# A state scan: two of three du*B products are formed on ScalarE with time on the partitions and turned back by TensorE

### What is the reference?

```
def step(s, inp):
    d_t, B_t, C_t, u_t = inp
    dA = jnp.exp(d_t[..., None] * A)
    dBu = d_t[..., None] * B_t[:, None, :] * u_t[..., None]
    s = s * dA + dBu
    y = jnp.einsum('bds,bs->bd', s, C_t)
    return (s, y)
...
y = ys.swapaxes(0, 1) + u * D
y = y * jax.nn.silu(z)
out = jnp.einsum('bld,ed->ble', y, out_proj_w)
return out + x
```

### Which lines change?

For a "turned" scan, two of each three from the seventh on, the product du*B is made on ScalarE in a layout with time on the partitions: du is turned once for each block by TensorE and copied to SBUF, the rows of B are turned once, and eight 128 x 128 activations with a scale for each partition form the product. TensorE turns these eight pieces into the scan's PSUM slot. For the other scans the broadcast and the product on VectorE stay. The gates move to GpSimd, C is held in a ring of 8 rows instead of 16, decay has three buffers, and all loops are unrolled. The B rows are stored beside those of C.

```
+    def turned(n):
+        b, i = n // NIT, n % NIT
+        return i % 3 != 0 and (b > 0 or i >= FIRST_TURNED)
...
+    jobs = []
+    for b in range(BATCH):
+        for i in range(NIT):
+            if b == 0 and i == 2:
+                jobs.append(("rows", 0))
+            if b == 0 and i in (3, 4):
+                jobs.append(("du", i - 3))
+            if b and i == 8:
+                jobs.append(("out", b - 1))
+            if b + 1 < BATCH and i in (20, 26):
+                jobs.append(("du", (b + 1) * NBLK + (i == 26)))
+            jobs.append(("scan", b * NIT + i))
+    jobs.append(("out", BATCH - 1))
+    slot_of = {job: j % SLOTS for j, job in enumerate(jobs)}
+    place = {job: j + 1 for j, job in enumerate(jobs)}
...
+                def turn_back(n):
+                    slot, z = slot_of["scan", n], z_of[n]
+                    pe.wait_ge(s_dub, z + 1)
+                    for q in range(TT):
+                        mm = pe.transpose(p_b[:, slot, q * P:(q + 1) * P], dub_t[:, z % 2, q], ident[:])
+                    mm.then_inc(s_b, 1)
...
+                def turn_du(k):
+                    b, blk, slot = k // NBLK, k % NBLK, slot_of["du", k]
+                    for q in range(TT):
+                        mm = pe.transpose(p_b[:, slot, q * P:(q + 1) * P], du[:, b, blk, q * P:(q + 1) * P], ident[:])
+                    mm.then_inc(s_b, 1)
...
+                for j, (kind, n) in enumerate(jobs):
...
+                    free(j)
...
+                    else:
+                        if turned(n):
+                            turn_back(n)
+                        else:
+                            broadcast(n)
+                        if n >= AHEAD:
+                            accumulate(n - AHEAD)
...
+                def make_decay(n):
+                    b, blk, s = n // NIT, n % NIT // STATE, n % STATE
+                    if n >= DECAYS:
+                        act.wait_ge(s_scan, n - DECAYS + 1)
+                    act.activation(decay[:, n % DECAYS], delta[:, b, blk], ACT.Exp,
+                                   scale=a_neg[:, blk, s:s + 1]).then_inc(s_dec, 1)
+
+                def times_b_turned(n):
+                    b, blk, s, z = n // NIT, n % NIT // STATE, n % STATE, z_of[n]
+                    if z >= 2:
+                        before = next(m for m in z_of if z_of[m] == z - 2)
+                        act.wait_ge(s_b, place["scan", before])
+                    act.wait_ge(s_bt, 1)
+                    act.wait_ge(s_dut, b * NBLK + blk + 1)
+                    for q in range(TT):
+                        ins = act.activation(dub_t[:, z % 2, q], du_t[:, b % 2, blk, q], ACT.Copy, scale=b_t[:, b, q, s:s + 1])
+                    ins.then_inc(s_dub, 1)
...
+                    elif kind == "scan":
+                        make_decay(n)
+                        if n + AHEAD < SCANS and turned(n + AHEAD):
+                            times_b_turned(n + AHEAD)
...
+                times_b(0)
+                for n in range(SCANS):
+                    if n + 1 < SCANS and not turned(n + 1):
+                        times_b(n + 1)
+                    scan(n)
+                    if n % NIT == 7 and n > NIT:
+                        add(n // NIT - 1)
+                    if n >= STATE and n % STATE == 1:
+                        skip(n // STATE - 1)
...
+                for n in range(SCANS):
+                    pool.wait_ge(s_scan, n + 1)
+                    pool.wait_ge(s_c[n % CRING], (n // CRING + 1) * 16)
+                    if n >= SLOTS:
+                        pool.wait_ge(s_acc, n - SLOTS + 1)
+                    pool.tensor_tensor(hc[:, n % SLOTS], h[:, n % SLOTS], c_bc[:, n % CRING], ALU.mult).then_inc(s_hc, 1)
+                    if n >= STATE and n % STATE == 2:
+                        gate(n // STATE - 1)
```

More of the change, by code:

```diff
@@ L183, in _ @@
                         sp.wait_ge(s_crow, chunk + 1)
-                        sp.dma_start(scratch["c"][chunk // CPB, :, half * CH:(half + 1) * CH],
-                                     crow[16:32, chunk % 2]).then_inc(s_stc[chunk % 2], 16)
+                        sp.dma_start(scratch["bc"][chunk // CPB, :, half * CH:(half + 1) * CH],
+                                     crow[:, chunk % 2]).then_inc(s_stc[chunk % 2], 16)
                 sp.wait_ge(s_const, 16 * (1 + len(SCAN_CONSTANTS)))
@@ L389, in mamba_scan @@
     NIT = NBLK * STATE
+    SCANS = BATCH * NIT
     SLOTS = 3
-    OUT = SLOTS - 1
+    DECAYS = 3
+    CRING = 8
+    TT = SEQ // P
+    FIRST_TURNED = 6
+    AHEAD = 3
+    def turned(n):
[16 more added lines that the diff above has]
+    place = {job: j + 1 for j, job in enumerate(jobs)}
+    z_of = {n: z for z, n in enumerate(n for n in range(SCANS) if turned(n))}
     with Phase(nc, "scan") as ph:
@@ L399, in mamba_scan @@
         w_out = const["out_proj"]
-        c_bc = ph.sb("c_bc", [P, STATE, SEQ])
-        decay = ph.sb("decay", [P, 2, SEQ])
+        c_bc = ph.sb("c_bc", [P, CRING, SEQ])
+        rows_b = c_bc[0:STATE, CRING // 2:CRING // 2 + BATCH]
+        decay = ph.sb("decay", [P, DECAYS, SEQ])
         h = ph.sb("h", [P, SLOTS, SEQ])
@@ L405, in mamba_scan @@
         zs = ph.sb("zs", [P, NBLK, SEQ])
+        b_t = ph.sb("b_t", [P, BATCH, TT, STATE])
+        du_t = ph.sb("du_t", [P, 2, NBLK, TT, P])
+        dub_t = ph.sb("dub_t", [P, 2, TT, P])
         y1 = u
@@ L410, in mamba_scan @@
         s_a = ph.sem("a_ready")
-        s_c = [ph.sem(f"c_loaded{i}") for i in range(STATE)]
+        s_c = [ph.sem(f"c_loaded{i}") for i in range(CRING)]
+        s_rows = ph.sem("b_rows_loaded")
         s_uz = ph.sem("u_zs_loaded")
-        s_b = ph.sem("b_broadcast")
+        s_b = ph.sem("slot_filled")
+        s_bt = ph.sem("b_turned_copied")
+        s_dut = ph.sem("du_turned_copied")
+        s_dub = ph.sem("dub_made")
         s_dec = ph.sem("decay_ready")
@@ L420, in mamba_scan @@
         s_y = ph.sem("y_gated")
-        s_o = ph.sem("out_proj_done")
         s_x = ph.sem("residual_added")
-        hold = ph.sem("wait_passed")
+        broadcasts = [0]
+        for n in range(SCANS):
+            broadcasts.append(broadcasts[-1] + (not turned(n)))
         with ph.block() as block:
@@ L428, in _, with c_row @@
             def _(sp):
[L429 to L433, removed]
+                def c_row(n):
+                    b, s, r = n // NIT, n % STATE, n % CRING
+                    if n >= CRING:
+                        sp.wait_ge(s_hc, n - CRING + 1)
+                    elif r >= CRING // 2:
+                        sp.wait_ge(s_b, place["rows", 0])
+                    sp.dma_start(c_bc[:, r], scratch["bc"][b, STATE + s:STATE + s + 1, :].to_broadcast([P, SEQ])).then_inc(s_c[r], 16)
@@ L434, in _, with u_and_z @@
+                def u_and_z(b):
                     if b:
-                        sp.wait_ge(s_o, b)
+                        sp.wait_ge(s_b, place["out", b - 1])
                     sp.dma_start(u[:], scratch["u"][b]).then_inc(s_uz, 16)
                     sp.dma_start(zs[:], scratch["zs"][b]).then_inc(s_uz, 16)
[L439 to L459, removed]
+                sp.dma_start(rows_b, scratch["bc"][:, 0:STATE, :].rearrange("b s t -> s b t")).then_inc(s_rows, 16)
+                for n in range(SCANS):
+                    c_row(n)
+                    if n % NIT == 14:
+                        u_and_z(n // NIT)
             @block.tensor
             def _(pe):
[L463 to L467, removed]
-                    for c in range(CPB):
-                        mm = pe.matmul(p_b[:, i % SLOTS, c * CH:(c + 1) * CH], sel[:, i % STATE],
-                                       bc_split[:, bass.ds(b * SEQ + c * CH, CH)], start=True, stop=True)
+                def free(j):
+                    if j >= SLOTS:
+                        kind, n = jobs[j - SLOTS]
+                        if kind == "scan":
+                            pe.wait_ge(s_scan, n + 1)
+                        elif kind == "du":
+                            pe.wait_ge(s_dut, n + 1)
+                        elif kind == "rows":
+                            pe.wait_ge(s_bt, 1)
+                        else:
+                            pe.wait_ge(s_x, n + 1)
@@ new lines, in broadcast @@
+                def broadcast(n):
+                    b, s, slot = n // NIT, n % STATE, slot_of["scan", n]
+                    for c in range(CPB):
+                        mm = pe.matmul(p_b[:, slot, c * CH:(c + 1) * CH], sel[:, s],
+                                       bc_split[:, b * SEQ + c * CH:b * SEQ + (c + 1) * CH], start=True, stop=True)
+                    mm.then_inc(s_b, 1)
[5 more added lines that the diff above has]
+                    mm.then_inc(s_b, 1)
@@ new lines, in turn_rows @@
+                def turn_rows():
+                    slot = slot_of["rows", 0]
+                    pe.wait_ge(s_rows, 16)
+                    for b in range(BATCH):
+                        for q in range(TT):
```

(111 more changed lines are left out.)

### What did one profiled run look like?

The page is one execution under the profiler, slowest core; times in us unless marked ns, Lnnn a source line. Parts: engine busy times, 40 slices in busy tenths (PEclk is TensorE's granted clock), DMA queues, the critical chain, the costliest instruction groups (busy, mean ns, idle before and its releaser), DMA issues. The chain is left out here.

```text
span 2094.5 us, 25887 instructions
## 1 busy us (share of the span) xinstructions
PE 1576.4 (75%) x9291; PEld 860.4 (41%) x9291; DVE 1485.0 (71%) x1836; ACT 1040.1 (50%) x1617; POOL 495.9 (24%) x340
## 2 busy tenths in 40 slices
PE   5656777767777328599547888888888759999997
PEld 2222222222223313399223333333332337888886
DVE  4877999999994664276238878778776247776665
ACT  5763323233332002143234667767767527887886
POOL 0224666576661006500730000000000000000000
PEclk9977999999998558799767999999999869999999
DMA  2115231404103001154418110111110004111100
GB/s 96 63 62 212 73 128 40 156 14 152 40 0 105 30 0 55 59 151 136 53 29 253 51 33 22 28 32 29 21 33 2 1 8 175 62 51 41 51 21 41
DMA packets 79039, 136.56 MB, mean 65 GB/s; under 512 B 13963, under 2 KB 43916, under 8 KB 77772
## 3 DMA queue, kind: packets, MB, share of 16 engines
q1 hardware_dynamic: 72788, 126.32, 19.0%
q0 software_dynamic: 6144, 8.82, 2.2%
HBM read 96.47 MB, written 38.14 MB: 64 GB/s over the span
## 5 line engine op out<-in xcount | busy, mean ns | idle before, releaser
L1657 ACT ACTIVATE attn_prob<-attn_p_s 128x512 f32<-128x512 f32 (+3 forms) x768 | 334.2, 489 | 174.2 <-PE attn_p_s L1525 101.9
L1721 DVE TENSOR_REDUCE attn_mx<-attn_p_m 128x2 f32<-128x1024 f32 (+2 forms) x320 | 345.3, 1114 | 75.9 <-PE attn_p_m L1553 40.2
L450 PE MATMUL scan_p_y<-scan_hc,main_ident 128*128 128x512 f32 x512 | 265.2, 642 | 113.3 <-POOL scan_hc L590 101.5
L590 POOL TENSOR_TENSOR scan_hc<-scan_h,scan_c_bc 128x1024 f32<-128x1024 f32 x128 | 304.6, 2381 | 162.2 <-DVE scan_h L550 162.2
L512 ACT ACTIVATE scan_decay<-mamba_delta,scan_a_neg 128x1024 f32 (+1 forms) x128 | 147.0, 1149 | 311.5 <-DVE scan_h L550 311.5
L550 DVE TENSOR_TENSOR_SCAN scan_h<-scan_decay,scan_p_b 128x1024 f32<-128x1024 f32 x128 | 291.1, 2277 | 0.0
L2060 DVE TENSOR_TENSOR experts_gl<-experts_g,experts_gh 128x1024 fp32r<-128x1024 f32 x128 | 156.5, 1223 | 102.7 <-ACT experts_gh L2038 102.6
L450 PEld LDWEIGHTS scan_p_y<-scan_hc,main_ident 128*128 128x128 f32 x512 | 92.8, 198 | 238.3 <-POOL scan_hc L590 155.6
L2034 ACT ACTIVATE experts_g<-experts_p_h,later_b 128x1024 f32<-128x1024 f32 x128 | 143.4, 1120 | 70.8 <-PE experts_p_h L2006 70.8
L1572 PE MATMUL attn_p_s<-attn_qs,attn_ks 51*128 51x512 bf16 (+3 forms) x768 | 130.0, 335 | 62.4 <-ACT attn_prob L1657 61.4
L542 DVE TENSOR_TENSOR scan_p_b<-mamba_du,scan_p_b 128x1024 f32<-128x1024 f32 x128 | 154.6, 1211 | 15.1 <-PE scan_p_b L469 15.0
(11 more groups left out here) (283 smaller groups left out, 2770.7 us busy)
## 6 DMA issues: line engine op xcount, KB each, us to landing
scan_c_bc<-c_scratch SPq DMA_DIRECT2D x64, 512.0 KB, 3.6
experts_share<-wt_scratch SPq DMA_DIRECT2D x32, 512.0 KB, 3.7
kx_scratch<-attn_parts SPq DMA_DIRECT2D x24, 256.0 KB, 6.0
qx_scratch<-attn_parts SPq DMA_DIRECT2D x24, 256.0 KB, 5.9
attn_ks<-kx_scratch SPq DMA_DIRECT2D x32, 192.0 KB, 4.0
attn_qs<-qx_scratch SPq DMA_DIRECT2D x64, 96.0 KB, 4.1
slots_scratch<-router_zeros SPq DMA_DIRECT2D x10, 512.0 KB
experts_xr<-slots_scratch SPq DMA_DIRECT2D x16, 320.0 KB, 3.2
```

Source lines behind the costliest of these rows:

```text
L450: mm = pe.matmul(p_y[:, c * CH:(c + 1) * CH], ident[:], hc[:, i % SLOTS, c * CH:(c + 1) * CH], start=(s == 0), stop=(s == STATE - 1))
L590: pool.tensor_tensor(hc[:, i % SLOTS], h[:, i % SLOTS], c_bc[:, s], ALU.mult).then_inc(s_hc, 1)
L1657: act.activation(prob[:, n % RING, h, 0:CH - q0], p_s[:, e % 3, 0:CH - q0], ACT.Exp, scale=SCALE).then_inc(s_exp, 1)
L1721: dve.tensor_reduce(mx[:, c, :, pairs[0]:pairs[0] + n, qt:qt + 1], p_m[:, x, :, 0:n * wd].rearrange("p g (h w) -> p g h w", h=n), AX.X, AL ...
```

### How fast was the old version?

| What | Value |
|---|---|
| Profiled execution | 2096.5 us, span 2094.5 us |
| First and last scan start | 175.7 us, 633.3 us |
| Two scans in a row in the middle start at | 499.67 us, 502.98 us |
| Busy in 400 to 500 us | VectorE 96.14, TensorE 72.41, GpSimd 63.66, ScalarE 31.03 us |
| Granted TensorE clock there | 0.95 of full speed |
| One broadcast matmul of B (two for each scan) | 399 ns mean |

### What was expected?

Four nearly level engines (VectorE 365 us, TensorE about 355, ScalarE about 340, GpSimd 324) plus 25 to 30 us of mutual waits gave a scan stage of some 393 us, 64 us less: 2035 us, between 2008 and 2066 us.

### Did it help?

New time over old: 0.9747, so faster.

The kernel after the change takes 2045.5 us (median of four runs, 2040.7 to 2047.5), the kernel before beside it 2097.9 us. The ratio is 0.9747, 95% interval 0.9728 to 0.9766: 52 us faster. The forecast was 2035 us, between 2008 and 2066 us.

What follows compares the result with a forecast made beforehand.

Steps and rivals of the forecast that it cites:

- The prices of the single pieces of new work: Scan stage, ScalarE and TensorE: eight scaled copies take 2.4 us, eight turns some 1.1 us.
- each further scaled copy: ScalarE in the scan stage: a further 128x128 copy adds about 0.30 us, eight of them 2.4 us.
- the eight turns on TensorE: TensorE in the scan stage: four turns take 0.65 us, so eight take some 1.1 us.
- some 340 us of work for ScalarE: ScalarE in the scan stage: 128 decays of at most 1.15 us and 80 x 2.4 us, about 340 us.
- The 355 us for TensorE: TensorE in the scan stage: sums at 1.98 us, turns at 1.1 us, remaining broadcasts and projections, about 355 us.
- VectorE's own share: VectorE in the scan stage: 128 x 2.28 + 48 x 1.21 us and some 15 us of skips and adds, 365 us.
- The step that failed: Scan stage: four nearly level engines, three slots and ten-odd extra jobs add 25 to 30 us of mutual waits.
- The two sizes: Scan stage: VectorE's remaining work, 365 us, and the mutual waits, 25 to 30 us.
- 393 us: Scan stage from first scan to last: some 393 us, 64 us less, all on the path to the end.
- the way to a slower kernel: ScalarE in the scan stage: copies that do not overlap make 9.7 us for three scans; slower had chance 0.04.
- The 2110 us: Whole kernel if copies do not overlap, 3.2 us for each scan, with waits for the turned slot in series.

### Why was the prediction right in time and sign, and wrong about the waits?

The main cause of the gain is that 80 of the 128 products leave VectorE, which set the pace. In the scan stage VectorE's work fell from 446.7 to 347.9 us and the stage, from the first scan's start to the last one's end, from 459.9 to 400.8 us. With the products put back on VectorE, nothing turned, and the rest of the change kept (unrolled loops, gates on GpSimd, a third decay buffer, eight rows of C) the stage took 444.9 us and the kernel 2086.0 us, against 2104.7 us for the kernel before on the same chip. So 15.0 of the 59.1 us come from the rest, and 44.1 us from the products. Of the 15.0 us the gates are probably the greater part: VectorE's work fell by 12.7 us, and seven gates had cost it 12.26 us.

- The prices of the single pieces of new work were right. The prediction took 0.30 us for each further scaled copy of 128x128 on ScalarE from four copies elsewhere in the kernel; eight take 2.44 us. The Trainium skill, "ScalarE: Activation LUTs", section "What ACT_TABLE_LOAD costs", states that an activation with one pointer operand takes about 280 ns + 0.833 ns for each element, and that neighbours overlap by about 93 ns; for 128 elements that makes an estimate of 387 ns alone and 294 ns in a row. The trace agrees, with 389 ns for one and 2.44 us for eight. For the eight turns on TensorE it took 1.1 us; they take 1.04 us. It forecast some 340 us of work for ScalarE, 355 for TensorE and 324 for GpSimd; measured from the first scan's start to the last one's end are 331, 351 and 312 us. The 355 us for TensorE do not follow from the terms given: 128 sums at 1.98 us and 80 products at 1.1 us make 341 us, and two matmuls of 0.399 us for each of the 48 broadcasts make 38 us more, ahead of the projections. These are whole records, which overlap in a row: two broadcast matmuls behind each other took 0.59 us.
- VectorE's own share was put too high: 365 us, as a sum of whole records. They overlap by about 0.1 us, so three scans take 6.63 us and not 6.83. Between the first scan's start and the last one's, the stretch that was forecast, VectorE was busy 345.6 us. Of the 19 us too much about 7 are work that lies outside this stretch (two products ahead of it; the last scan, the last skip and the last add behind it), and about 12 are overlap.
- The step that failed is the one on the waits. The prediction said that four engines would be nearly level, and that with three slots and the extra jobs they would hold each other up for 25 to 30 us; that size had no working behind it. VectorE's idle time from the first scan's start to the last one's end was 52.9 us. About half of it, 24.8 us, was no general lack of slack but one closed chain, which the prediction left out. By it three scans took 8.36 us: scan, its product with C on GpSimd, the sum of that on TensorE, the broadcast of B that TensorE's program has behind this sum, the product on VectorE, the next scan. Nothing in the data ties the broadcast to the sum. With the broadcast put ahead of the sum, and nothing else changed, three scans took 7.66 us, the stage 374.7 instead of 400.8 us and the kernel 2016.9 us, and VectorE's idle time fell to 28.2 us. With half of ScalarE's copies left out instead, the stage stayed at 400.6 us. The Trainium skill, "PSUM — Partial Sum Buffer", section "Engine vs sequencer instructions", states that matmuls start and complete in program order. The trace agrees: the broadcast's slot was free at 217.4 us, and the broadcast still came after the sum that began at 217.70 us. That the 28.2 us which remained are near the 25 to 30 us of the forecast does not confirm its reason: 8.6 of them stand ahead of the third to sixth product, before any scan is turned, and 8.4 ahead of three additions of the residual, which wait for the output projection.
- The two sizes erred in opposite ways, 19 us too much work and about 25 us too little waiting, so that 393 us were forecast from the first scan's start to the last one's and 398.5 us measured (179.1 to 577.6). That the time came within 11 us of the forecast is in part luck.
- The prediction named as the way to a slower kernel that the copies on ScalarE would not overlap, which would make 9.7 us for three scans, and a time of 2110 us. The 2110 us do not follow: 9.7 us for three scans is less than the 9.93 us (3 x 3.31) of the kernel before, and the waits that were to be added had no size. The copies do overlap: decays and copies for three scans take 7.80 us in a row when nothing holds ScalarE up.

### What carries over to other kernels?

When work is moved off the engine that sets the pace and all engines come out nearly level, adding up their busy times is not enough: follow one period of the loop from a row back to itself, through every engine's program order, and see whether that chain is longer than the fullest engine. A fill that waits only for a free slot belongs ahead of a sum that waits for fresh data; here the place of the broadcast in one engine's program was worth 26 us of a 400 us stage. Such an order can stand in a program at little cost: the kernel before had the same one, and VectorE, then the fullest engine, waited 15.0 us for broadcasts in all. If no engine is full and the same short gap comes back in each period, look for such a chain before making any single operation cheaper.

### What did the runs show that was not expected?

Cutting the chain brought more than the gap in the regular threes. VectorE's waits for the broadcast fell from 44.8 us, 40 times, to 17.9 us, 12 times, since waits at the seams went too: behind the addition of a residual a wait of 1.80 us for the broadcast disappeared, and behind the first block's end one of 3.28 us shrank to 0.70 us.

```profile
DVE scan_p_b L630 <- PE scan_p_b L506: 44.8, 40, 4.5
DVE scan_p_b L636 <- PE scan_p_b L506: 17.9, 12, 4.5
```

The first line is of the kernel after, the second of the one with the broadcast ahead of the sum (us in all, times, longest).

An engine that is slightly too slow need not cost anything for a while: with the early broadcast ScalarE needed 7.80 us and VectorE 7.66 us for three scans, and for three threes in a row VectorE ran without a gap (209.12 to 232.11 us).

The stages behind the scan, whose code is the same, differed by up to 9.8 us between the profiled executions of the six kernels (1447.1 to 1456.9 us from VectorE's first instruction behind the scan stage to the end). The length of the stage told the kernels apart better than the time of one execution.
